# Attention on TensorE: score groups of an ordinary block taken in pairs, with the maxima spread between the score tiles

**Trace summary.** How to read it: one execution, slowest core, us unless ns; L and a number is a source line. 1 busy time by engine, 2 the same in 40 slices (tenths; PEclk the granted TensorE clock), 3 DMA queues, 4 the chain that set the end, 5 groups by cost and what they waited for, 6 DMA issues and landing times. The chain is left out here.

```text
span 6310.1 us, 70489 instructions
## 1 busy us (share of the span) xinstructions
PE 5748.7 (91%) x19792; PEld 2778.5 (44%) x19792; DVE 4411.5 (70%) x5001; ACT 2973.3 (47%) x4432; POOL 3985.0 (63%) x1787
## 2 busy tenths in 40 slices
PE   6999999999997899999999999789999999999997
PEld 4455544554554555455454445433333333333332
DVE  3765675665664476566566566368888888988889
ACT  2444444444443344444444444256655656555563
POOL 0765665675666266566566566446777666776666
PEclk8999999999999799999999999889999999999999
DMA  3001000000000200100100100212222222222222
GB/s 100 4 5 25 13 5 17 21 5 17 21 5 32 56 6 5 32 6 3 34 4 5 31 7 5 79 47 72 76 78 75 74 67 79 84 75 73 72 72 72
DMA packets 148140, 246.12 MB, mean 39 GB/s; under 512 B 53776, under 2 KB 54544, under 8 KB 143392
## 3 DMA queue, kind: packets, MB, share of 16 engines
q1 hardware_dynamic: 143568, 214.41, 11.5%
q0 software_dynamic: 4240, 27.86, 2.1%
HBM read 191.35 MB, written 25.69 MB: 34 GB/s over the span
## 5 line engine op out<-in xcount | busy, mean ns | idle before, releaser
L371 POOL TENSOR_TENSOR a_p_sum<-a_p_sum,a_probs 128x1024 f32<-128x1024 f32 x896 | 2136.4, 2384 | 1108.7 <-ACT a_probs L471 1073.8
L471 ACT ACTIVATE a_probs<-a_scores 128x1024 f32<-128x1024 f32 x1024 | 1043.0, 1025 | 2008.7 <-DVE a_scores L553 1057.4
L533 DVE TENSOR_REDUCE a_col_max<-a_mx 128x8 f32<-128x512 f32 x2048 | 1349.3, 686 | 635.3 <-PE a_mx L693 629.6
L1082 POOL TENSOR_TENSOR m_work<-m_du,m_work 128x1024 f32<-128x1024 f32 x512 | 1212.2, 2378 | 565.8 <-DVE m_work L1231 453.0
L1256 DVE TENSOR_TENSOR_SCAN m_work<-m_da,m_state,m_work 128x512 f32<-128x512 f32 x1024 | 1255.6, 1267 | 101.9 <-ACT m_da L1182 90.9
L722 PE MATMUL a_oa<-a_probs,a_v 128*64 128x512 f32 x4096 | 1123.4, 627 | 9.7 <-DVE a_weighed L562 9.3
L1352 PE MATMUL m_yp<-m_work,m_ident 128*128 128x512 f32 x2048 | 1060.2, 642 | 0.0
L708 PE MATMUL a_scores<-a_m_lo,a_k_hl 128*128 128x512 f32 x2048 | 933.8, 456 | 108.3 <-ACT a_probs L471 106.3
L693 PE MATMUL a_mx<-a_k_pos,a_m_hi 128*128 128x512 f32 x2048 | 859.2, 448 | 90.2 <-DVE a_col_max L533 56.9
L709 PE MATMUL a_scores<-a_m_pos,a_k_row 128*128 128x512 f32 x2048 | 818.3, 400 | 0.0
L1182 ACT ACTIVATE m_da<-m_delta,m_a_neg 128x512 f32<-128x512 f32 x1024 | 680.8, 683 | 241.1 <-DVE m_work L1256 237.9
(11 more groups left out here) (142 smaller groups left out, 5068.2 us busy)
## 6 DMA issues: line engine op xcount, KB each, us to landing
m_work<-b_rows SPq DMA_DIRECT2D x512, 256.0 KB, 3.2
a_xn<-x SPq DMA_DIRECT2D x2, 4096.0 KB, 16.6
v_rows<-a_probs SPq DMA_DIRECT2D x128, 64.0 KB, 1.8
a_v<-v_rows SPq DMA_DIRECT2D x16, 512.0 KB, 4.8
a_k_hl<-a_k_pos POOLq DMA_DIRECT2D x16, 512.0 KB, 4.7
a_k_row<-a_k_pos POOLq DMA_DIRECT2D x16, 512.0 KB, 7.1
a_k_hl<-a_q POOLq DMA_DIRECT2D x16, 512.0 KB, 9.2
a_x_res<-x SPq DMA_DIRECT2D x64, 128.0 KB, 2.8
```

What stands on the lines that cost most here:

```text
L371: nc.gpsimd.tensor_tensor(p_sum[:, sl, :, :], p_sum[:, sl, :, :], probs[:, g % RP, :, :], ALU.add).then_inc(sum_pool, 1)
L471: nc.scalar.activation(probs[:, g % RP, :, :], sc[:, g % 2, :, :], ACT.Exp).then_inc(exp_act, 1)
L533: nc.vector.tensor_reduce(col_max[:, qt, c * 8:(c + 1) * 8], mx[:, k % 2, :].rearrange("p (y x) -> p y x", x=WW), AX.X, ALU.max).then_inc( ...
L1082: nc.gpsimd.tensor_tensor(h[:, st % HR, :, :], du[:, q, 2 * pair:2 * pair + 2, :], b_all[:, st % BR, :].unsqueeze(1).to_broadcast([P, 2, T ...
```

**Starting point.**

| what | value |
|---|---|
| median of three runs | 6314.74 us (6306.82 to 6329.73) |
| profiled execution, its own time | 6312.16 us |
| its span, first to last instruction | 6310.1 us |
| mean granted TensorE clock | 0.957 of full speed |
| TensorE matmuls (PE) busy | 5748.7 us (91%) |
| VectorE (DVE) busy | 4411.5 us (70%) |
| GpSimd (POOL) busy | 3985.0 us (63%) |
| ScalarE (ACT) busy | 2973.3 us (47%) |

**Computes.**

```python
q = q.reshape(B * NUM_HEADS, DIM_HEAD_QK, HW).transpose(0, 2, 1)
k = k.reshape(B * NUM_HEADS, DIM_HEAD_QK, HW)
v = v.reshape(B * NUM_HEADS, DIM_HEAD_V, HW).transpose(0, 2, 1)
attn = jnp.einsum('bnd,bdm->bnm', q, k) * SCALE + pos_embed_rel(q, height_rel, width_rel)   # rel_h + rel_w
attn = jax.nn.softmax(attn, axis=-1)
out = jnp.einsum('bnm,bmd->bnd', attn, v)
```

**Patch.** In an ordinary block TensorE takes the 16 groups as 8 pairs: the four score tiles of a pair with a maximum between any two of them, then the two weighings of the pair before. The 32 maxima are dealt out over the first six pairs (6, 5, 6, 6, 5, 4), VectorE's additions of width logits go to the second group of each pair, and the other steps (take the weighed values, totals, inversion, spread, normalisation, query maximum, turn, height logits) get places by pair. The last block of a head keeps the order by groups.

```diff
@@ -188,15 +188,16 @@
             return EXP0 + B * NG + g + 1
 
 
-        MAX_COUNT = (2, 3, 3, 3, 3, 3, 3, 3, 3, 3, 3, 0, 0, 0, 0, 0)
-        MAX_AT = [range(sum(MAX_COUNT[:g]), sum(MAX_COUNT[:g + 1])) for g in range(NG)]
-
-        HEIGHT_AT, HEIGHT_COPY_AT, LESS_AT, TURN_AT, R_HI_AT, R_LO_AT = 14, 0, 11, 13, 13, 15
+        MAX_COUNT = (6, 5, 6, 6, 5, 4, 0, 0)
+        MAX_AT = [range(sum(MAX_COUNT[:p]), sum(MAX_COUNT[:p + 1])) for p in range(NG // 2)]
+
+        LESS_AT, R_HI_AT = 11, 13
+        TAKE_IN, TOTAL_IN, INVERT_IN, SPREAD_IN, NORM_IN, QUERY_IN, TURN_IN, HEIGHT_IN, R_LO_IN = 1, 2, 3, 3, 6, 5, 6, 7, 7
         TAKE_AT, TOTAL_AT, SPREAD_AT, INVERT_AT, NORM_AT, FIRST_AT = 2, 4, 5, 4, 6, 10
         Q_LOW_AT, W_LOW_AT = 6, 9
         N_CONST = 5
 
-        ADD = (2, 5, 8, 11, 12, 13, 14, 15)
+        ADD = (1, 3, 5, 7, 9, 11, 13, 15)
 
         def added(H, i, g):
 
@@ -582,22 +583,28 @@
                     def body(ii, sl, before, after):
                         i = 2 * ii + sl
                         B = H * NB + i
-                        near = after in (1, 2)
+                        if after in (1, 2):
+                            for p in range(NG // 2):
+                                if p == 0:
+                                    height_copy(B + 1)
+                                column_max(B + 1, MAX_AT[p][:2])
+                                if before and p == TAKE_IN:
+                                    take_weighed(B)
+                                if before and p == INVERT_IN:
+                                    invert_totals(B)
+                                if before and p == NORM_IN:
+                                    normalise(B, 1 - sl)
+                                column_max(B + 1, MAX_AT[p][2:4])
+                                if p == R_LO_IN:
+                                    r_lo(B + 1, 1 - sl)
+                                add_width(B, i, 2 * p + 1)
+                                column_max(B + 1, MAX_AT[p][4:])
+                                if p == QUERY_IN:
+                                    query_max(B + 1)
+                            return
                         for g in range(NG):
                             if before and g == TAKE_AT:
                                 take_weighed(B)
-                            if near and g == HEIGHT_COPY_AT:
-                                height_copy(B + 1)
-                            if near:
-                                column_max(B + 1, MAX_AT[g][:1])
-                            if near and g == LESS_AT:
-                                query_max(B + 1)
-                            if near and g == R_LO_AT:
-                                r_lo(B + 1, 1 - sl)
-                            if near and g in ADD:
-                                add_width(B, i, g)
-                            if near:
-                                column_max(B + 1, MAX_AT[g][1:])
                             if before and g == INVERT_AT:
                                 invert_totals(B)
                             if before and g == NORM_AT:
@@ -769,38 +776,67 @@
                         if opens:
                             pe.wait_ge(k_in[0], H * 48 + 48)
                         stand_apart(pe, passed)
-                        for g in range(NG):
-                            ks = list(MAX_AT[g]) if near else list(LEAD_MAX.get(g, ())) if after == 3 else []
-
-                            def some_max(n):
-                                for k in ks[:n]:
-                                    max_scores(B + 1, 1 - sl, k)
-                                del ks[:n]
+                        def half_way(g):
 
                             if opens and g == NG // 2:
                                 pe.wait_ge(k_in[1], H * 48 + 48)
                                 stand_apart(pe, passed)
+
+                        def values(g):
                             if opens and g in (2, 2 + NG // 2):
                                 pe.wait_ge(v_in[g > 2], H * 16 + 16)
                                 stand_apart(pe, passed)
 
-                            width = not (near and g in ADD)
-                            scores(B, g, 0, sl, width)
-                            some_max(1)
-                            scores(B, g, 1, sl, width)
-                            some_max(len(ks))
+                        if near:
+                            for p in range(NG // 2):
+                                ks = list(MAX_AT[p])
+
+                                def some_max(n):
+                                    for k in ks[:n]:
+                                        max_scores(B + 1, 1 - sl, k)
+                                    del ks[:n]
+
+                                half_way(2 * p)
+                                for n in range(2 * GK):
+                                    if p > 0 and n == 0:
+                                        some_max(1)
+                                    scores(B, 2 * p + n // GK, n % GK, sl, n < GK)
+                                    some_max(1)
+                                some_max(len(ks))
+                                values(2 * p)
+                                for g in (2 * p, 2 * p + 1):
+                                    if g >= 2:
+                                        weigh(B, g - 2)
+                                    elif before and not (opens and g == 0):
+                                        late(g)
+                                if before and p == TOTAL_IN:
+                                    totals(B, 1 - sl, B + 2)
+                                if before and p == SPREAD_IN:
+                                    spread(B)
+                                if p == TURN_IN:
+                                    turn(B + 1)
+                                if after == 2 and p == HEIGHT_IN:
+                                    height_logits(B + 2, i + 2, B)
+                            return
+
+                        for g in range(NG):
+                            ks = list(LEAD_MAX.get(g, ())) if after == 3 else []
+                            half_way(g)
+                            values(g)
+                            scores(B, g, 0, sl, True)
+                            for k in ks[:1]:
+                                max_scores(B + 1, 1 - sl, k)
+                            scores(B, g, 1, sl, True)
+                            for k in ks[1:]:
+                                max_scores(B + 1, 1 - sl, k)
                             if g >= 2:
                                 weigh(B, g - 2)
                             elif before and not (opens and g == 0):
                                 late(g)
                             if before and g == TOTAL_AT:
-                                totals(B, 1 - sl, B + 2 if near else B + 1)
+                                totals(B, 1 - sl, B + 1)
                             if before and g == SPREAD_AT:
                                 spread(B)
-                            if after == 2 and g == HEIGHT_AT:
-                                height_logits(B + 2, i + 2, B)
-                            if near and g == TURN_AT:
-                                turn(B + 1)
                             if after == 3:
                                 for u in UNIT_AT.get(g, ()):
                                     unit(H + 1, u)
```

**Predicted.** TensorE was taken to bound the ordinary blocks. Savings of 2.5, 1.9 and 1.6 us less a 1.4 us wait gave 4.6 us a block, times 56 about 255 us: 6,060 us, 8 times in 10 between 5,980 and 6,170 us.

**After the run.** Faster: a run takes 1.6% less time than it did.

The changed kernel takes 6210.11 us (median of four runs, 6206.69 to 6211.05); the ratio to the kernel before is 0.9843, 95% interval 0.9825 to 0.9861. That is 105 us less, where 255 us less was predicted, and the time lies outside the predicted range. The profiled execution has a span of 6208.7 us; the mean granted clock, 0.955, is about what it was (0.957).

What follows compares the result with a forecast made beforehand.

Steps and rivals of the forecast that it cites:

- TensorE sets the pace in the ordinary blocks: In the 56 ordinary blocks of 64, TensorE sets the pace, VectorE close behind; one block takes 54.9 us.
- The 47 us of a block without waits: Ordinary block: TensorE was put at about 47 us without waits, against some 39 us of VectorE work.
- spreading the maxima between score tiles: TensorE's wait for VectorE's reduction of the maxima, 4.3 us a block: 2.5 us of it taken as saved.
- taking the width additions out of a row of five: Score tiles held up by width logits of five groups in a row: 1.9 us a block saved.
- two weighings back to back: Weighings of a pair: one switch between them spared, about 0.2 us a pair, 1.6 us a block by estimate.
- an addition could be exposed in every pair: VectorE's addition behind queued reductions: eight exposed at 1.2 us, adding 5.2 us a block, 6,605 us; slower given chance 0.06.
- the query maximum costs a wait of about 1.4 us before the turn: Query maximum in the sixth pair, turn one pair later: 3.2 us addition, 0.4 maximum, 2.6 ScalarE; about 1.4 us wait.
- pairs, with the places of the additions: Table row for the groups taken in pairs: predicted 1.6 us a block saved, from switches spared between weighings.

**Why the prediction was wrong: the query maximum was priced without the sums beside it.**

The main cause of the small gain is a collision between VectorE and GpSimd. The query maximum needs two additions of 64x256 elements whose operands both lie in SBUF. They take 0.42 us each when GpSimd is idle, and 2.1 to 2.5 us each when GpSimd's running sums (2.4 us each) lie back to back beside them. In the changed kernel they do in all 56 blocks that the change acts on, the ordinary ones. So the query maximum came late, ScalarE's subtraction after it, and TensorE stood idle 2.9 us a block before the turn and in 44 of the 56 blocks ran the pair behind it partly at half clock. With just the three sums beside it left out, the changed kernel took 5975.5 us instead of 6210.1; with three other sums left out it took 6211.8. The collision costs 235 us.

The page "SBUF — State Buffer" of the Trainium skill states in its section "Who interferes with whom" that a VectorE instruction with two SBUF inputs contends with a GpSimd instruction that reads SBUF. Its section "Summary: rules for kernel authors" adds that the one that issues second blocks until the first has finished, in the Trainium skill's words "fully blocks". The traces agree: each held addition starts while a sum of GpSimd runs and ends about 0.28 us after that sum, less than the 0.42 us that an addition takes alone. The section of the Trainium skill named first also says that a VectorE instruction with at most one SBUF input, outside the faster two-port modes, does not contend. The width addition, one of whose inputs is the score buffer in PSUM, agrees, with 1.22 us beside GpSimd's sums and 1.22 without.

Point by point:

- That TensorE sets the pace in the ordinary blocks was right: it is the engine whose waits and clock moved the time in every run that moved it. The 47 us of a block without waits do not follow from the rows, which give 48.7 (54.9 less 4.3 and 1.9), but nothing in the sum uses them.
- That spreading the maxima between score tiles saves 2.5 us of waiting a block was right in part. Without the collision on either side, spread maxima took 5975.5 us and bunched ones 6079.2, so they save 1.9 us a block. But that is against pairs with bunched maxima; the wait for a reduction that the 2.5 us were taken from (21.5 us of weight loads in some five blocks) did not fall, as it stands at 28.9 in the changed kernel. Taking the groups in pairs raises it, from 21.2 to 39.2 us in the same window without the three sums, and the prediction did not price that. With the collision the spreading makes the kernel 107 us slower (6210.1 against 6103.1), because it moves the query maximum from a gap between two sums into the middle of them. The share of the wait that would go was a guess and not read from a row.
- That taking the width additions out of a row of five saves 1.9 us a block: the wait was real, and it went, but its cause was misread. In the kernel before, without those three sums, the five additions still stood in a row, the wait was gone and the time was 6176.3 instead of 6316.1 us. It was the collision, which the kernel before already paid with 140 us.
- That two weighings back to back save 0.2 us a pair: the weighings of the block shown take 1.01 us alone before the change (673.69 to 674.70 us) and 1.87 us in two (714.54 to 716.41 us), 0.15 us a pair. The first score matmul behind a weighing is followed after 0.34 us (702.14 to 702.48) and the others after 0.23, once in a pair instead of twice, which makes 0.26 us a pair. So the size was near, by an estimate that named no row.
- That an addition could be exposed in every pair, the way in which the change would have cost 5.2 us a block, did not come: score tiles waited for an exponential 0.8 us in all over some five blocks.
- That the query maximum costs a wait of about 1.4 us before the turn is the step that failed. It took the two additions at 3.2 us, as their rows showed them, for the length of the operation; most of that was already waiting (0.86 us without the sums), and with another place beside GpSimd it became 4.6. These 1.4 us more are the whole excess of the wait, which was 2.8 us in the block shown and 2.9 in the mean. The low clock behind it, which the prediction left out, cost about 1.3 us more: the 235 us over 56 blocks are 4.2 us a block, and 2.9 of them are the wait.

About the clock: with ten matmuls of no use put into the wait, the granted clock behind it stayed at 1.00 instead of 0.67, and the kernel took 6138.7 us, 71 us less with more work, again 1.3 us a block. The kernel before had stretches at the lower clock in its ordinary blocks too, about 100 us in all against 160 in the changed kernel and 18 in the changed kernel without the three sums, so the mean granted clock hardly moved (0.957 to 0.955).

The terms side by side, in us a block from the start of one turn to the next (mean of the 56 ordinary blocks, one profiled execution of each kernel; the three sums are those beside the query maximum):

| step | predicted | measured | from |
|---|---|---|---|
| wait behind the row of width additions | saves 1.9 | saves 2.6 | kernel before, 55.0, and without the three sums, 52.5 |
| pairs, with the places of the additions | saves 1.6 | saves 1.3 | 52.5, and pairs with bunched maxima without the three sums, 51.1 |
| maxima spread between score tiles | saves 2.5 | saves 1.9 | 51.1, and the changed kernel without the three sums, 49.2 |
| query maximum before the turn | costs 1.4 | costs 4.2 | 49.2, and the changed kernel, 53.5 |
| net | saves 4.6 | saves 1.6 | |

The measured column adds up by construction, as each kernel is compared with the next; it divides the gain and does not prove a cause. The kernels without the three sums ran once each, and the runs of the kernel before lie between 6285 and 6330 us, so differences of a few tenths of a us a block are not resolved. The first three terms together saved 5.8 us of a predicted 6.0; it is the fourth that took the gain.

**What to carry to other kernels.**

Before an operation's mean is put into a sum, look at its fastest and slowest record: 0.42 and 2.5 us for one shape means that something else decides, and a reordering moves it. By these runs an addition of two SBUF operands on VectorE that stands on the critical path belongs where GpSimd is idle, and a change that speeds up the engines around it must be checked for which GpSimd operation it will then meet. A short idle stretch of TensorE can cost more than its length, here 1.3 us on top of 2.9; the matmuls behind it show it by their distance.

**What the runs showed of the hardware that was not expected.**

An addition of two SBUF operands on VectorE was stretched five- to sixfold beside GpSimd's sums (0.42 to between 2.1 and 2.5 us), while the profile counts the held time as VectorE's busy time, without any wait beside it. TensorE, idle 2.8 us in the block shown, took 5.13 us from the turn to the next weighings, with a granted clock of 0.67, against 3.56 us and 1.00 where that time was filled with useless matmuls.
